# Joining the second feed-forward stage and the seventh attention stage in one block, with earlier eviction of the output banks

### What does this kernel compute?

```python
# layer L2: self-attention, cross-attention (not shown), then feed-forward "f2"
h = relu(x @ ff_w1 + ff_b1)              # 256 -> 1024
x = layernorm(x + h @ ff_w2 + ff_b2) * ln3_g + ln3_b     # eps 1e-5
# layer L3: causal cross-attention "a6", 8 heads of 32, no output projection
Q, K, V = x @ Wq + bq, ctx @ Wk + bk, ctx @ Wv + bv
x = layernorm(x + softmax(Q K^T / sqrt(32), causal) V) * gamma + beta   # eps 1e-6
```

### What does the change do?

f2 and a6 share one block, so the engines don't meet between them. The stacks, the rows beside them, kvT and V are allocated once for a4, a5, f2 and a6, so the fixed rows are written once, before a4. The first context load and the blanking of V for a6 are put at the start of f2. In f2, the eight transposes get eight different banks and another order, the weight chunks are split in a new order, and the first product waits for half of them. At the end of a unit the four banks are taken out at once; the rest of each tile's sum follows one tile per step.

```diff
-BLOCKS = [["a0", "a1", "a2", "a3"], ["moe"], ["a4", "a5"], ["f2"], ["a6"]]
+BLOCKS = [["a0", "a1", "a2", "a3"], ["moe"], ["a4", "a5"], ["f2", "a6"]]
...
 # attention block, SyncE: fixed rows of the stacks
-            sp.wait_ge(c_fixed, number + 1)
-            sp.dma_start(stacks[ROW_HIGH:P:4, ...], same(fixed[0:32, 0, :], 2 * GS)) ...
-            (two more transfers, and waits for all three)
+            if not follows:
+                (the same)
...
                 if kind == "kvld":
+                    if follows and j == base:
+                        continue
...
             def bank_free(*key):
                 n = ring[key]
+                if n < 3 and follows:
+                    pe.wait_ge(c_hD.sem, c_hD.at("f2", 0, NT - QT + (1, 2, 4)[n]))
...
 # feed block
+        evicted = raw[:, 0:QT * D].rearrange("p (t d) -> p t d", d=D)
+        def turned(j):
+            return RING[j % 4] if j < 2 or j >= 6 else OUTS[j - 2][:, :]
+        order = [0, 1, 6, 7, 2, 3, 4, 5]
+        def split_at(n):
+            return range(0, f.chunks // 2) if n == 1 else range(f.chunks // 2 + n - 4, f.chunks // 2 + n - 3) if n >= 4 else ()
+        @block.sync
+        def _(sp):
+            sp.dma_start(held["kvT"][:, :, :], io["ctxT"][0:1, :, :, :]...).then_inc(c_kv.sem, 16)
         @block.gpsimd
         def _(pool):
+            blank_values(pool, held["V"], att["a6"])
...
 # TensorE
                     if m == 0:
-                        pe.wait_ge(c_wlow.sem, c_wlow.at(st, 0, f.chunks))
+                        pe.wait_ge(c_tlow.sem, c_tlow.at(st, 0, 2))
+                        pe.wait_ge(c_wlow.sem, c_wlow.at(st, 0, f.chunks // 2))
+                    if m == 2:
+                        pe.wait_ge(c_tlow.sem, c_tlow.at(st, 0, 4))
...
+                    if i == 0:
+                        pe.wait_ge(c_tlow.sem, c_tlow.at(st, 0, QT * KB))
+                        pe.wait_ge(c_wlow.sem, c_wlow.at(st, 0, f.chunks))
...
 # VectorE
-            def add(unit):
+            def evict(unit):
                 for t in range(QT):
-                    n = unit * QT + t
                     dve.wait_ge(c_h.sem, c_h.at(st, 0, unit * QT + t + 1))
-                    dve.tensor_tensor(junk[:, :], OUTS[t][:, 0:D], wrowf[:, 0, :], ALU.add).then_inc(c_hD.sem, 1)
-                    dve.drain()
-                    dve.tensor_tensor(y[:, t % 2, :], junk[:, :], X[:, n, :], ALU.add)
-                    moments(dve, st, unit, t)
-                    if n >= 1:
-                        centre(dve, st, (n - 1) // QT, (n - 1) % QT)
+                    dve.tensor_tensor(evicted[:, t, :], OUTS[t][:, 0:D], wrowf[:, 0, :], ALU.add).then_inc(c_hD.sem, 1)
+            def add(unit, t):
+                n = unit * QT + t
+                dve.drain()
+                dve.tensor_tensor(y[:, t % 2, :], evicted[:, t, :], X[:, n, :], ALU.add)
+                moments(dve, st, unit, t)
+                if n >= 1:
+                    centre(dve, st, (n - 1) // QT, (n - 1) % QT)
...
-                i = m - f.ahead + 1
-                if i >= f.hb and i % f.hb == 0:
-                    add(i // f.hb - 1)
-            add(QT - 1)
+                unit, t = divmod(m - f.ahead + 1, f.hb)
+                if unit >= 1 and t == 0:
+                    evict(unit - 1)
+                if unit >= 1 and 1 <= t <= QT:
+                    add(unit - 1, t - 1)
+            evict(QT - 1)
+            for t in range(QT):
+                add(QT - 1, t)
+            centre(dve, st, QT - 1, QT - 1)
```

More of the change, by code:

```diff
@@ L434, in centre, with blank_values @@
                           ALU.mult).then_inc(c_xh.sem, 1)
+    def blank_values(pool, V, a):
+        pool.memset(V[:, :, :, :], 0.0)
+        pool.drain()
+        pool.memset(V[:, :, :, :].rearrange("p n t (h s) -> p (n t h) s", s=a.slot)[:, :, a.dk:a.dk + 1], 1.0)\
+            .then_inc(c_blank, 1)
     def load_feed(sp, st):
@@ L444, in load_feed, with attention_block, hold @@
         sp.dma_start(raw[:, 0:hb * P * 2 * KB], io[f"{st}w"]).then_inc(c_raw, 16)
-    def attention_block(mem, stages):
+    held = {}
+    def attention_block(mem, stages, block=None, kept=None):
         def sb(name, shape, dt):
             return mem.enter_context(nc.sbuf_tensor(f"{name}_{stages[0]}", shape, dt))
-        base = sum(B * len(s) for s in BLOCKS[:BLOCKS.index(stages)] if s[0][0] == "a")
+        def hold(name, shape, dt):
+            if name not in held:
+                held[name] = (kept or mem).enter_context(nc.sbuf_tensor(f"{name}_{stages[0]}", shape, dt))
+            return held[name]
+        follows = block is not None
+        base = B * int(stages[0][1:])
         units = {base + n: unit for n, unit in enumerate((st, b) for st in stages for b in range(B))}
@@ L457, in attention_block @@
         masked = any(att[st].mask is not None for st in stages)
-        number = sum(s[0][0] == "a" for s in BLOCKS[:BLOCKS.index(stages)])
-        xs = sb("xs", [P, QT, D], F32)
+        number = {"a0": 0, "a4": 1, "a6": 2}[stages[0]]
+        kvT = hold("kvT", [P, KB, S], F32)
+        stacks = hold("stacks", [P, GS, 2, S], F32R)
+        narrow = hold("narrow", [64, 2, S], F32R)
+        V = hold("V", [P, 2, QT, SLOTS], F32)
+        if not follows:
+            xs = sb("xs", [P, QT, D], F32)
         xT = sb("xT", [P, KB, S], F32)
-        kvT = sb("kvT", [P, KB, S], F32)
         parts = sb("parts", [P, KB, 4, S], F32R)
+        probT = sb("probT", [P, 2, a0.per_group, S], F32)
+        oT = sb("oT", [P, G, S], F32)
         high, low = {"q": 1, "k": 2}, {"q": 0, "k": 3}
-        stacks = sb("stacks", [P, GS, 2, S], F32R)
         Q, K = stacks[:, :, 0, :], stacks[:, :, 1, :]
-        narrow = sb("narrow", [64, 2, S], F32R)
         mrow, fixed = narrow[0:8, :, :], narrow[32:64, :, :].bitcast(F32)
@@ L471, in attention_block @@
         mx = sb("mx", [P, 2, QT, 32], F32R)
-        V = sb("V", [P, 2, QT, SLOTS], F32)
-        probT = sb("probT", [P, 2, group, S], F32)
-        oT = sb("oT", [P, G, S], F32)
         o = sb("o", [P, 2, D], F32)
@@ L492, in attention_block @@
             lens = sb("lens", [8, KB, 4], F32)
-        x2T = xs[:, :, :].rearrange("p q d -> p (q d)").rearrange("p (k n) -> p k n", k=KB)
-        hT = [o[:, :, :].rearrange("p r d -> p (r d)"), oTn[:, :, :, :].rearrange("p r k n -> p (r k n)")]
-        block = mem.enter_context(nc.Block())
+        if masked:
+            x2T = xs[:, :, :].rearrange("p q d -> p (q d)").rearrange("p (k n) -> p k n", k=KB)
+            hT = [o[:, :, :].rearrange("p r d -> p (r d)"), oTn[:, :, :, :].rearrange("p r k n -> p (r k n)")]
+        if not follows:
+            block = mem.enter_context(nc.Block())
         work = list(schedule(stages, base))
@@ L655, in _ @@
                 sp.dma_start(total[NT * P:(NT + 2) * P, :].rearrange("(p n) d -> p (n d)", p=P), raw[:, 0:2 * D])                    .then_inc(m_cleared, 16)
-            sp.wait_ge(c_fixed, number + 1)
[L657 to L663, removed]
+            if not follows:
+                sp.wait_ge(c_fixed, number + 1)
+                sp.dma_start(stacks[ROW_HIGH:P:4, :, :, :].rearrange("p g a n -> p (g a) n").bitcast(F32),
+                             same(fixed[0:32, 0, :], 2 * GS)).then_inc(c_static, 16)
+                sp.wait_ge(c_static, 48 * number + 16)
+                sp.dma_start(stacks[ROW_HIGH:P:32, :, 1, :].bitcast(F32), same(fixed[0:4, 1, :], GS))\
+                    .then_inc(c_static, 16)
+                sp.dma_start(stacks[ROW_PEN:P:64, :, 0, :].bitcast(F32),
+                             same(fixed[0:2, 1 if length else 0, :], GS)).then_inc(c_static, 16)
+                sp.wait_ge(c_static, 48 * (number + 1))
             for kind, j, n in work:
@@ L733, in _ @@
                 pool.drain()
[L734 to L742, removed]
+            if not follows:
+                pool.memset(fixed[:, 0, :], 0.0)
+                pool.memset(fixed[:, 1, :], 1.0).then_inc(c_fixed, 1)
+                pool.drain()
+                if first:
+                    scale(0)
+                blank_values(pool, V, a0)
             def first_query(j, blk):
@@ L1243, in _, with feed_block @@
                                       ALU.mult).then_inc(c_centred.sem, 1)
-    def feed_block(mem, stages):
+    def feed_block(mem, stages, block):
         st = stages[0]
@@ L1268, in chunk @@
             return slice(q * S, (q + 1) * S)
+        def split_at(n):
+            return range(0, f.chunks // 2) if n == 1 else range(f.chunks // 2 + n - 4, f.chunks // 2 + n - 3) if n >= 4 else ()
         landed = 48
+        @block.sync
+        def _(sp):
+            sp.dma_start(held["kvT"][:, :, :], io["ctxT"][0:1, :, :, :].rearrange("o p k n -> (o p) k n"))\
+                .then_inc(c_kv.sem, 16)
         @block.gpsimd
         def _(pool):
+            blank_values(pool, held["V"], att["a6"])
             pool.wait_ge(c_rawb, 64)
@@ L1282, in _ @@
         def _(pe):
[L1283 to L1294, removed]
```

(62 more changed lines are left out.)

### What did one profiled run look like?

How to read it: one execution, slowest core, us unless ns; L and a number is a source line. 1 busy time by engine, 2 the same in 40 slices (tenths; PEclk the granted TensorE clock), 3 DMA queues, 4 the chain that set the end, 5 groups by cost and what they waited for, 6 DMA issues and landing times. The chain is left out here.

```text
span 2824.8 us, 44338 instructions
## 1 busy us (share of the span) xinstructions
PE 2533.6 (90%) x16014; PEld 1392.6 (49%) x16014; DVE 1782.3 (63%) x4360; ACT 1399.3 (50%) x1921; POOL 745.5 (26%) x889
## 2 busy tenths in 40 slices
PE   5998988988999999997999994899999999784986
PEld 2444433333344444445999993344344433473553
DVE  2666677677677777763567772677777777343554
ACT  1544454544555555564368782355555555431332
POOL 3233334432311111101036652111122221123022
PEclk7999999989999999997999997799999999897999
DMA  6122212112233223210047784232322221002331
GB/s 173 48 48 68 55 44 74 40 51 51 51 92 106 62 74 92 72 37 30 31 153 218 222 220 95 63 85 58 112 58 77 81 69 32 1 1 37 95 89 43
DMA packets 102795, 219.70 MB, mean 78 GB/s; under 512 B 19138, under 2 KB 35394, under 8 KB 101298
## 3 DMA queue, kind: packets, MB, share of 16 engines
q1 hardware_dynamic: 93746, 204.81, 26.5%
q0 software_dynamic: 8832, 12.06, 2.4%
HBM read 100.34 MB, written 12.58 MB: 40 GB/s over the span
## 5 line engine op out<-in xcount | busy, mean ns | idle before, releaser
L1038 ACT ACTIVATE probT_a<-scores 128x1024 f32<-128x1024 f32 (+3 forms) x832 | 786.0, 950 | 719.6 <-PE scores L871 435.6
L1137 DVE CUSTOM_DVE_ANT_0 ring<-ring,maskb_a 128x512 f32<-128x512 f32 x1024 | 681.4, 719 | 181.0 <-PE ring L889 152.3
L889 PE MATMUL ring<-stacks_a 64*128 64x512 f32 (+7 forms) x1664 | 466.4, 413 | 72.5 <-DVE negm_a L1135 20.0
L910 PE MATMUL outputs<-probT_a,V_a 128*32 128x512 f32 (+6 forms) x3328 | 450.1, 585 | 18.8 <-ACT probT_a L1038 9.6
L1135 DVE TENSOR_REDUCE negm_a<-ring 128x1 f32<-128x512 f32 (+3 forms) x640 | 331.2, 564 | 166.5 <-PE ring L895 117.2
L850 PE MATMUL scores<-stacks_a 64*128 64x512 f32 (+7 forms) x1664 | 415.1, 478 | 0.0
L850 PEld LDWEIGHTS scores<-stacks_a 64*128 64x128 f32 (+1 forms) x1664 | 165.5, 187 | 437.4 <-issue 344.9
L889 PEld LDWEIGHTS ring<-stacks_a 64*128 64x128 f32 (+1 forms) x1664 | 236.0, 192 | 191.8 <-DVE negm_a L1137 75.9
L1181 DVE SCALAR_TENSOR_TENSOR parts_a<-ring,wcol,parts_a 128x512 fp32r<-128x512 f32 x112 | 84.1, 751 | 236.9 <-ACT parts_a L1085 236.9
L811 POOL TENSOR_SCALAR maskb_a<-ints_a 128x1024 bf16<-128x1024 int32 x32 | 116.4, 3639 | 394.6 <-DMA ints_a<-in_mask 348.0
L821 POOL TENSOR_TENSOR ve<-mv,epsilon 128x1 f32<-128x1 f32 x96 | 18.2, 189 | 756.4 <-DVE mv L1111 756.4
(11 more groups left out here) (229 smaller groups left out, 3732.6 us busy)
## 6 DMA issues: line engine op xcount, KB each, us to landing
stacks_a<-parts_a SPq DMA_DIRECT2D x672, 128.0 KB
raw<-in_moew SPq DMA_DIRECT2D x92, 512.0 KB, 4.2
ints_a<-in_mask SPq DMA_DIRECT2D x32, 512.0 KB, 3.3
swapped_a<-maskT_a SPq DMA_DIRECT2D x32, 256.0 KB, 3.6
wt<-in_w SPq DMA_DIRECT2D x7, 1024.0 KB, 4.8
kvT_a<-in_ctxT SPq DMA_DIRECT2D x12, 512.0 KB, 3.3
wrow<-in_row SPq DMA_DIRECT2D x7, 512.0 KB, 6.2
stacks_a<-narrow_a SPq DMA_DIRECT2D x224, 8.0 KB
```

The source lines that it names most:

```text
L889: last = pe.matmul(bank("S", j, n, e)[:, 0:w], Q[rows, g, qt * P:(qt + 1) * P], K[rows, g, 0:w], start=True, stop=not a.causal)
L910: last = pe.matmul(OB[x * slot:(x + 1) * slot, q0:S], V[:, m % 2, kb, c:c + slot], probT[:, kb % 2, x, q0:S], start=(kb == 0), stop=(kb == ...
L1038: act.activation(probT[:, kb % 2, 2 * p:2 * p + 2, q0:S], scores_bank(j, n)[:, :, q0:S], ACT.Exp, bias=0.0, scale=-1.0).then_inc(c_exp.sem, 1)
L1137: least = dve.tensor_tensor_reduce(sc, sc, maskb[:, m % 2, qt, :], 1.0, BIG * 2, ALU.add, ALU.min, out)
```

### How fast was the old version?

| | |
|---|---|
| time, median of 3 | 2829.58 us (2826.92 to 2835.9) |
| profiled execution, its own time | 2826.65 us |
| its span | 2824.8 us |
| mean granted TensorE clock | 0.94 |
| TensorE busy over the span | 2533.6 us (90%) |
| VectorE busy | 1782.3 us (63%) |
| ScalarE busy | 1399.3 us (50%) |
| GpSimd busy | 745.5 us (26%) |

### What did the forecast say?

TensorE was taken to set the pace in f2, at 2.82 us a step. Turns 21.5, opening 4.5 and seam 19.5 sum to 45.5 us: 2829.6 - 45.5 is about 2784 us, range 2772 to 2798.

### Did it help?

Faster: a run takes 1.7% less time than it did.

The changed kernel takes 2782.9 us (median of 4, 2770.97 to 2783.52) against 2828.53 us (2826.92 to 2835.9, 4 runs) of the kernel before: ratio 0.9828, 95% interval 0.9807 to 0.9848. The profiled execution took 2783.24 us, with a span of 2781.3 us; TensorE is busy 91% of it.

The account below looks back on a forecast made before the run.

Parts of the forecast that it names:

- opening: At f2's start: with half of the splits the first product starts some 6 us sooner, the second still waits: minus 4.5 us.
- turns: Between f2's units: four evictions in a row free the banks, sums fit idle time, 1.5 us stays lost: minus 21.5 us.
- seam: From f2 to a6: query product starts near 2578, key product at about 2581.7, no long kvT wait: minus 19.5 us.
- strongest way to the other side: Spread sums overrun f2's steps and the new buffer layout slows a4, a5, a6 by 2%: about 2832 us; slower 0.02.

### Why was the prediction right in its sum, and where its terms were off?

The forecast was 2784 us, 45.5 us less than before, made of 4.5 us at the opening of the feed-forward, 21.5 at the turns of its units, and 19.5 at the seam to the attention stage. Measured were 2782.9 against 2828.53 us, ratio 0.9828 (0.9807 to 0.9848). The main cause is shown: the two places where TensorE stood still gave back 22.9 us (turns of a unit, where VectorE held the output banks and the next input) and 20.3 us (seam, where the first keys waited for a context load behind rewritten constants) of the span, and putting either back alone lost about the same again: with VectorE's old handling of the output banks the 28 steps took 102.81 us instead of 78.96, and with the fixed rows written again ahead of the context load the seam took 49.59 us instead of 29.50. Their medians rose from 2782.9 to 2803.1 and 2798.7 us, and their ratios to the kernel before from 0.9828 to 0.9912 and 0.9903.

A low part, in what follows, is the remainder that VectorE makes of each hidden block for the second product of the feed-forward.

1. **Turns: right in kind, mis-sized by 1.4 us, and the work of its two parts not seen.** The prediction said that four evictions in a row free all banks before TensorE wants them, that the rest of a tile fits into the 2.13 us that VectorE idles per step, and that 1.5 us stay lost, for which it gave no reason (22.9 less 1.5, put down as 21.5). Nothing stayed lost: 28 steps took 28 x 2.82 us. It was close. At the first turn the last two banks came free at 2479.72 and 2480.05, behind the end of TensorE's first product at 2479.51 and not ahead of it as foretold, but 0.3 to 0.4 us before TensorE took them; and the last of the four sums left VectorE no idle time between the low parts at 2489.31 and 2492.13. Nor is the early eviction enough. With the banks taken out at once and the sums kept in one go, the steps took 94.21 us instead of 101.86: 7.65 us from the early eviction, and 15.25 more once the sums were spread. Four chains in one go put 10.45 us instead of 2.82 between two low parts, partly since they wait for GpSimd's multiplication by the gain, and TensorE stood 4.07 us for the next one. Before the change the waits for banks had covered part of that wait. What spreading would win without the early eviction was not measured.

2. **Part of a turn's price was TensorE's clock.** Of the 6.7 us lost at the first turn before the change, 0.83 + 1.32 + 1.44 = 3.6 us were waits for banks. Most of the other 3.1 was slower work: six matmuls took 2.76 us instead of 1.55, and groups of three 1.01 instead of 0.51. The windows of before show it (stretch, busy us of TensorE, its weight loads, VectorE, ScalarE and GpSimd, granted clock, DMA share, GB/s):

```profile
2479.00:2482.00 3.00, 2.17 (x12) 1.62 (x10) 2.60 (x7) 1.27 (x2) 0.61 (x2) 1.00 0.00 0
2482.00:2485.00 3.00, 1.09 (x4) 0.72 (x3) 2.69 (x8) 0.00 (x0) 2.29 (x5) 0.73 0.00 0
2485.00:2488.00 3.00, 2.15 (x7) 1.86 (x8) 2.76 (x7) 0.00 (x0) 2.69 (x6) 0.50 0.00 0
2488.00:2491.00 3.00, 3.00 (x16) 2.71 (x15) 0.77 (x2) 1.27 (x2) 2.25 (x3) 0.63 0.00 0
```

   After TensorE had been busy 1.09 of 3 us, it had 0.50 of its clock, that is 1.2 of 2.4 GHz, while it already worked again. After the change it is busy 3.00 of every 3 us through the same turn, at 1.00. The Trainium skill ("TensorE: Matmul & The Clock Gate", section "What's actually happening") says that a gate sets the clock to half or full by how busy the array has been recently; by that rule, the trace agrees. The prediction read the turn's price from the step times and so had the clock's share in it without naming it.

3. **Opening: 1.2 us off in the changed kernel's profile, within 0.4 us in five others.** Foretold were 4.5 us. The opening took 24.95 us before and 19.27 in the changed kernel's profile, 5.68 less; in the five other profiles with the same code there it took 20.63 to 20.81, 4.1 to 4.3 less. So the 5.68 are the lucky one of six. Half of the splits let TensorE run three first products early, in 4.36 us close behind its transposes instead of 6.72 us after a wait of 4.79. What differs between the six is TensorE's clock. In the five, TensorE then waited 2.3 us for the first low part, and the six matmuls of the next first product took 2.62 to 2.76 us, at a granted clock of 0.50 to 0.53 over 2 us. So it was in the kernel with the engines' meeting put back:

```profile
2443.09 0.95 PE L1355 MATMUL ring<-weights_f,hidden_f 128*128 128x256 f32 x6 [2.28 <-DVE hidden_f L1411]
...
2445.01 2.68 PE L1340 MATMUL scores<-tokens_f,weights_f 128*128 128x512 f32 x6
```

   In the changed kernel's profile TensorE waited 1.72 us, the clock stayed at 1.00, and the same six took 1.55 us (2458.22). The prediction had no term for this.

4. **Seam: right in kind, with two terms missed that nearly cancel.** The prediction put 19.5 us on the end of the wait for kvT (the context) and of the engines' meeting, and said that VectorE's tail of the last unit stays. Measured were 20.33: the tail (last low part to VectorE's end) grew from 13.27 to 14.32 us, as four evictions now stand ahead of the first sum and GpSimd's gain holds up the chain; the step from there to the query product fell from 5.43 to 0.95; from query to key product from 18.78 to 3.55; and from the key product to the first reduction from 12.35 to 10.68. Sum: +1.05 - 4.48 - 15.23 - 1.67 = -20.33. With the turn put back the tail was 13.26 us again. The last term was not foreseen either, and most of it is TensorE's clock: the key product itself took 3.75 us before, behind 15.17 us of standing, at a granted clock of 0.50 from 2601 to 2604, and 2.19 us after, directly behind the query product, at 0.75 from 2558 to 2561.

5. **What made the seam dear was the rewriting of the fixed rows, and the seam's causes don't add.** Loading the context late, but with nothing ahead of it, cost 1.1 us of waiting, so the load itself was never the price. Joining the blocks while the fixed rows are still written between them took 49.59 us, against 49.83 in the kernel before: the transfers started only 1.3 us earlier behind VectorE's end (2.30 against 3.58 us), and the longer tail ate most of that. With the rows kept and the context loaded early, but the engines meeting, the seam took 35.22 us, 14.6 less than before; joining the blocks on top of that won 5.7 us, 4.6 of them between VectorE's end and the query product.

6. **That the total met the forecast to 0.1 us is luck.** The medians differ by 45.6 us where 45.5 were forecast. In the profiles the changed part won 48.9 us, 3.4 more than forecast (47.4 with the usual opening); the stages ahead of it, whose work the change leaves as it is, ended 4.9 us later in the changed kernel's profile, and the rest of the attention stage took 0.5 more. The first is scatter and not the change: in the seven profiles of kernels that have the changed kernel's code up to there, VectorE ended the stage in front between 2428.22 and 2441.84 us, with the kernel before at 2436.93. This scatter is larger than any miss of the terms.

7. **The forecast's strongest way to the other side did not happen.** It was that the spread sums overrun each step and the held buffers slow the attention stages. The steps kept 2.82 us, and the last attention stage took 211.73 us behind its first reduction, against 211.23. Its 2832 us were not added up: the 20 us named for the attention stages, on top of 2784, give 2804, and the overrun that should have made the rest had no price.

### What carries over to other kernels?

When an engine both gives back a buffer and makes the next input, take both off its long chain: give the buffers back first, and spread the rest over steps that have room; giving them back early alone left 15 of the 23 us here. Before joining two stages, look at what the transfer queue does ahead of the first load that the new stage waits for: constants rewritten at the start of a stage held the queue for 17 us here, and the load behind them alone cost 1 us. Put parts back one at a time, and together: waits that run side by side hide each other, so that the join of the blocks was worth next to nothing with the rows rewritten and 5.7 us without. And look at TensorE's clock behind a wait: here the price of a turn was 6.7 us where the waits were 3.6.

### What did the runs show of the hardware?

- Copying 1 MB of constants from one on-chip buffer to the stacks takes long: the issue of the transfers behind it came 11.8 us later (2549.86 to 2561.65, in the kernel that writes the fixed rows again), with the DMA engines 0.84 to 0.93 busy between 2552 and 2560 at some 100 GB/s. The two transfers behind it, 64 and 32 KB, held the queue for another 5.0 us (2562.29 to 2567.25), at 20 GB/s and a DMA share of 0.16. The 512 KB load of the context from HBM landed 3.2 us after its issue, at up to 402 GB/s.
- TensorE's clock was at its half level after three waits of 0.83, 1.32 and 1.44 us that came within 5.5 us, and the loss fell in the work behind them (2.76 us for 1.55). The clock may have a share in the scatter of the stages in front: in the window from 50 to 100 us, where the kernels don't differ, the granted clock was 0.75 in the changed kernel's profile and 0.90 in that of before and of the kernel with the meeting put back, and VectorE came to the same reduction of X at 397.93 us in the first and at 390.04 and 383.27 in the others. That the clock makes this scatter is not shown: with the sums not spread it was 0.71 in that window, and the stage in front of the feed-forward still ended at 2435.56, ahead of the changed kernel's 2441.84. One execution of the changed kernel took 2770.97 us, for a reason that stays open.
- VectorE's sum of two on-chip operands took 0.43 us with GpSimd idle (2481.63) and 0.79 us at 2487.28, beside GpSimd's multiplication by the gain from 2486.68, itself 1.10 us instead of 0.74 and started beside VectorE's low part of 2486.49. The Trainium skill ("SBUF — State Buffer", section "SBUF: two separate sides") says that such an operation and one of GpSimd that reads the buffer take turns on a shared pair of ports, the later one waiting in full; by that rule, the trace agrees. Spread over the steps, these waits fell into idle time.
